# Three stages of a long transformer program: side steps split in the mixture, scaling moved in the quantised stage, loop re-ordered in the selective stage

## What was changed

In the mixture, the clearing of the sorted buffer is moved ahead of the stage (its zeros into a spare place), the sorted rows are loaded in parts of 2, 6 and 7 blocks instead of 5, 5 and 5, the up weights of a block are asked for before the down weights of the block before it, and the first block's rows are turned once one of the four shared additions is done. ScalarE's Ln and two Exps of a background job are put behind three successive blocks instead of behind one. In the quantised stage the scaling by the inverse is moved from VectorE to ScalarE, the limiting stays on VectorE behind the three outputs of the up products. In the selective stage two input products move from VectorE to GpSimd, GpSimd's gate steps go behind the job's input instead of ahead of it, and the job numbers of the side steps change.

```diff
@@ mixture: background steps of ScalarE (wkv_exp, wkv_log, wkv_invert are the three operations of wkv_scalar)
+        unit, part = divmod(s - 3, 4)
+        if unit >= 0 and part == 0:
+            wkv_log(k, e, 2 + unit)
+        if unit >= 0 and part == 1:
+            wkv_invert(k, e, 2 + unit)
+        if part == 2 and 0 <= unit < 3:
+            wkv_exp(k, e, 3 + unit)
-        if s < m.BLOCKS:
-            step(background, 6)
@@ mixture: VectorE (a job's last product after the fourth batch's scans, not the second's)
-    background = wkv_vector(k, e, [(2, 0), (2, 1), (3, 0), (3, 1)])
+    background = wkv_vector(k, e, [(2, 0), (2, 1), (3, 0), (3, 1)], 3)
@@ mixture: clearing, in top1_ahead_sync instead of top1_sync; memset in linear_pool
+    e.wait_ge(*k["m0_zeroed"].at(1))
+    e.dma_start(m.sorted..., m.zero...).then_inc(k["m0_cleared"].up(16), 16)
@@ mixture: rows
+    PARTS = 0, 2, 8, BLOCKS
-    for i in range(3):
-        s = slice(5 * i, 5 * i + 5)
-        e.dma_start(m.xst[:, s, :], ...)
+    top1_rows_sync(k, e, 0)
+    e.wait_ge(*k["m0_x_turned"].at(1))
+    top1_rows_sync(k, e, 1)
     for s in range(m.BLOCKS):
+        if s == 2:
+            top1_rows_sync(k, e, 2)
@@ mixture: weights (GpSimd)
-    for s in range(m.BLOCKS):
-        ... wgu[s] ... wd[s]
+    for s in range(m.BLOCKS + 1):
+        ... wgu[s] ... wd[s - 1]
@@ mixture: TensorE
+    e.wait_ge(*k["m0_shared_added"].at(1))
+    turn_x(0)
     e.wait_ge(*k["m0_shared_added"].at(4))
-    turn_x(0)
@@ quantised: VectorE
-    e.tensor_scalar(src, src, st[:, 1, c:c + 1], ROUND, ALU.mult, ALU.add)
@@ quantised: ScalarE, for the hidden values and for the rows
+            e.activation(x, x, ACT.Identity, scale=m.st[:, 1, 4 + tt % 4:5 + tt % 4], bias=k.eps_col(ROUND)).then_inc(k["q_hidden_scaled"].up(), 1)
+            e.activation(x, x, ACT.Identity, scale=m.st[:, 1, tt % 4:tt % 4 + 1], bias=k.eps_col(ROUND)).then_inc(k["q_rows_scaled"].up(), 1)
@@ selective: GpSimd (two products from VectorE; gates behind the input)
+        if n in (9, 11):
+            x = (n - 5) // 2
+            e.tensor_tensor(m.du[:, x, half(0)], m.dl[:, x, half(0)], m.u[:, x, half(0)], ALU.mult).then_inc(k["s_du"].up(), 1)
         e.tensor_tensor(m.bu[n % m.NBU][:, :, :], ...)
+        if n in m.GATE:
+            gate_part(m.GATE.index(n), True)
+        if n - 1 in m.GATE:
+            gate_part(m.GATE.index(n - 1), False)
@@ selective: job numbers
-    SKIP = [5, 7, 16, 19, 33, 35, 49, 52]
-    OUT = [7, 10, 19, 22, 35, 38, 52, 55]
-    GATE = [8, 12, 21, 25, 37, 40, 54, 57]
+    SKIP = [5, 7, 16, 20, 33, 36, 50, 53]
+    OUT = [8, 10, 21, 23, 36, 39, 53, 56]
+    GATE = [8, 12, 22, 26, 38, 41, 54, 57]
-    STEP = [23, 24, 27, 28, 29, 30, 31, 32]
+    STEP = [24, 25, 28, 29, 30, 31, 32, 33]
```

More of the change, by code:

```diff
@@ L23 @@
 SBUF = 229344
-EPS = {2.0 ** -23: 0, 1e-6: 1, 1e-5: 2, 1.0: 3, -ROUND: 4, 2.0 ** -23 * 1e-6: 5}
+EPS = {2.0 ** -23: 0, 1e-6: 1, 1e-5: 2, 1.0: 3, -ROUND: 4, 2.0 ** -23 * 1e-6: 5, ROUND: 6}
 SLOT = (0, 1, 0, 1, 0, 1, 2, 0)
@@ L81, in __init__ @@
         self.vecs = b("vecs", [P, d["vecs"].shape[1]])
-        self.eps = b("eps", [P, 6])
+        self.eps = b("eps", [P, 7])
         self.tf, self.gain = b("tf", [P, NB]), b("gain", [P, NB])
@@ L169, with wkv_vector @@
 WKV_STEPS = 24
-def wkv_vector(k, e, jobs):
+def wkv_vector(k, e, jobs, finish=1):
     for at, (l, ct) in enumerate(jobs):
@@ L190, in wkv_vector @@
                 yield
-            if b == 1 and at:
+            if b == finish and at:
                 wkv_finish(k, e, jobs[at - 1])
@@ L226, in wkv_finish, with wkv_exp, wkv_log, wkv_invert @@
     e.tensor_tensor(k.factors[SLOT[l]][:, ct, :], k.nb[j % 2][:, :], k.db[j % 2][:, :], ALU.mult).then_inc(k["factor_ready"].up(), 1)
+def wkv_exp(k, e, j):
+    e.wait_ge(*k["wkv_exponent"].at(j + 1))
+    e.activation(k.euk[:, :], k.euk[:, :], ACT.Exp).then_inc(k["wkv_euk"].up(), 1)
+def wkv_log(k, e, j):
+    db = k.db[j % 2]
+    e.wait_ge(*k["wkv_den"].at(j + 1))
+    e.activation(db[:, :], db[:, :], ACT.Ln).then_inc(k["wkv_logged"].up(), 1)
+def wkv_invert(k, e, j):
+    db = k.db[j % 2]
+    e.wait_ge(*k["wkv_logged"].at(j + 1))
+    e.activation(db[:, :], db[:, :], ACT.Exp, scale=-1.0).then_inc(k["wkv_inverse"].up(), 1)
 def wkv_scalar(k, e, jobs, parted=False):
@@ L683, in linear_pool @@
     m = k.linear
+    e.memset(k.top1.zero[:, :], 0.0).then_inc(k["m0_zeroed"].up(), 1)
     for v in m.v:
@@ L974, in __init__ @@
         self.s = [b(f"m0_s{i}", [P, HALF]) for i in range(4)]
+        k.at(k.spare_at)
+        self.zero = b("m0_zero", [P, C])
     def slots(self):
@@ L993, in top1_ahead_sync, with top1_rows_sync @@
     e.dma_start(m.revi[:, :, :], d["revi8"]).then_inc(k["load_m0_router"].up(16), 16)
+    e.wait_ge(*k["m0_zeroed"].at(1))
+    e.dma_start(m.sorted.rearrange("(s p) c -> p s c", p=P), m.zero[:, :].unsqueeze(1).to_broadcast([P, m.BLOCKS, C])).then_inc(k["m0_cleared"].up(16), 16)
+def top1_rows_sync(k, e, i):
+    m, a, b = k.top1, k.top1.PARTS[i], k.top1.PARTS[i + 1]
+    e.dma_start(m.xst[:, a:b, :], m.sorted[a * P:b * P, :].rearrange("(s p) c -> p s c", p=P)).then_inc(k[f"load_m0_x{i}"].up(16), 16)
 def top1_sync(k, e):
@@ L1066, in top1_shared_add @@
 def top1_shared_add(k, e, part):
-    for c in range(CT):
-        for h in range(NH):
+    for h in range(NH):
+        e.wait_ge(*k["m0_shared_down"].at(4 * part + 3 + h))
+        for c in range(CT):
             o = k.XT[:, c, half(h)]
-            e.wait_ge(*k["m0_shared_down"].at(4 * part + 4))
             e.tensor_tensor(o, o, k.banks[c * NH + h][:, :], ALU.add).then_inc(k["m0_shared_added"].up(), 1)
@@ L1124, in top1_scalar @@
         e.activation(m.xtok[:, tt, :], banks[1 + tt // 2][:, tt % 2 * C:(tt % 2 + 1) * C], ACT.Copy, scale=m.gate[:, tt:tt + 1]).then_inc(k["m0_x_ready"].up(), 1)
-    background = wkv_scalar(k, e, [(2, 0), (2, 1), (3, 0), (3, 1)])
     for n in range(4):
         top1_shared_silu(k, e, n)
-        step(background, 2)
+        if n == 0:
+            wkv_exp(k, e, 2)
     def x_out(s):
@@ L1173, in top1_pool @@
     e.wait_ge(*k["m0_rows"].at(1))
-    for s in range(m.BLOCKS):
[L1175 to L1181, removed]
+    for s in range(m.BLOCKS + 1):
+        if s < m.BLOCKS:
+            if s >= m.NG:
+                e.wait_ge(*k["m0_up"].at(s - m.NG + 1))
+            at = bass.IndirectOffsetOnAxis(ap=m.row_at[:, s:s + 1], axis=0)
+            e.indirect_dma_start(m.wgu[s % m.NG][:, :], None, d["m0_gu"], at).then_inc(k[f"load_m0_up{s % m.NG}"].up(16), 16)
+        o = s - 1
+        if o >= 0:
+            if o >= m.ND:
+                e.wait_ge(*k["m0_down"].at(o - m.ND + 1))
+            at = bass.IndirectOffsetOnAxis(ap=m.row_at[:, o:o + 1], axis=0)
+            e.indirect_dma_start(m.wd[o % m.ND][:, :], None, d["m0_down"], at).then_inc(k[f"load_m0_down{o % m.ND}"].up(16), 16)
     for i in range(m.NX):
@@ L1222, in turn_x @@
     def turn_x(s):
-        e.wait_ge(*k[f"load_m0_x{s // 5}"].at(16))
+        e.wait_ge(*k[f"load_m0_x{sum(s >= a for a in m.PARTS[1:3])}"].at(16))
         if s:
@@ L2485, in quantise, with quantise_limit @@
     e.wait_ge(k.v_steps.sem, k.v_tick())
[L2486 to L2489, removed]
+    e.reciprocal(st[:, 1, c:c + 1], st[:, 0, c:c + 1]).then_inc(done.up(), 1)
+def quantise_limit(k, e, src, done):
     e.tensor_scalar(src, src, ROUND + 127.0, ROUND - 127.0, ALU.min, ALU.max).then_inc(done.up(), 1)
@@ L2519, in quantised_vector @@
             e.wait_ge(k.v_steps.sem, k.v_tick())
-            quantise(k, e, m.st, m.tmp[i][:, :], 4 + tt % 4, k["q_hidden"])
+            quantise_inverse(k, e, m.st, m.tmp[i][:, :], 4 + tt % 4, k["q_hidden_inverse"])
+        tt = n - 1
+        if 0 <= tt < TT:
+            e.wait_ge(*k["q_rows_out"].at(tt + 1))
+            quantise_inverse(k, e, m.st, m.xt[tt % 2][:, :], tt % 4, k["q_rows_inverse"])
         tt = n - 3
@@ L2526, in quantised_vector @@
                 e.scalar_tensor_tensor(m.g[i][:, c:c + w], banks[b][:, 0:w], m.st[:, 0, tt % 4:tt % 4 + 1], m.sb[:, c:c + w], ALU.mult, ALU.mult).then_inc(k["q_up_out"].up(), 1)
+        tt = n - 4
+        if 0 <= tt < TT:
+            e.wait_ge(*k["q_hidden_scaled"].at(tt + 1))
+            quantise_limit(k, e, m.tmp[tt % 2][:, :], k["q_hidden"])
         tt = n - 1
         if 0 <= tt < TT:
-            e.wait_ge(*k["q_rows_out"].at(tt + 1))
-            quantise(k, e, m.st, m.xt[tt % 2][:, :], tt % 4, k["q_rows_rounded"])
+            e.wait_ge(*k["q_rows_scaled"].at(tt + 1))
+            quantise_limit(k, e, m.xt[tt % 2][:, :], k["q_rows_rounded"])
     condition_vector(k, e, 6, 0)
@@ L2561, in quantised_scalar @@
         if 0 <= tt < TT:
[L2562 to L2565, removed]
+            x = m.tmp[tt % 2][:, :]
+            e.wait_ge(*k["q_hidden_inverse"].at(tt + 1))
+            e.activation(x, x, ACT.Identity, scale=m.st[:, 1, 4 + tt % 4:5 + tt % 4], bias=k.eps_col(ROUND)).then_inc(k["q_hidden_scaled"].up(), 1)
+        tt = n - 1
```

(38 more changed lines are left out.)

32 lines of the change are left out of this document (8 added, 24 removed).

## The computation

```python
# condition: bidirectional scans over the side input (numerator / denominator), times sigmoid(x)
_, (nf, df) = lax.scan(step, init, (ekv_t, ek_t)); _, (nb, db) = lax.scan(step, init, (ekv_t, ek_t), reverse=True)
num, den = nf + nb - ekv + euk * vf, df + db - ek + euk      # euk = exp(min(u + k, 30))
base = sigmoid(r) * (num / maximum(den, 1e-8))

# layer 0 feed-forward: top-1 mixture of 8 experts (F = 512) and one shared expert
xs = x * sigmoid(top1 logit)
out = silu_mul(xs @ w_gate_up[e]) @ w_down[e] + silu_mul(x @ shared_gate_up) @ shared_down

# layer 2 feed-forward: rows and hidden values quantised to int8 range (hidden width 704)
s = max(max(abs(row)) / 127, 1e-8);  q = clip(round(row / s), -127, 127)

# layer 3 attention: selective scan, 512 channels x 16 states, over time
h[t] = exp(-delta[t] * A) * h[t-1] + delta[t] * u[t] * B[t];   y[t] = sum(h[t] * C[t]) + D * u[t]
```

## Where the time went without the edit

| what | us |
|---|---|
| time, median of 3 (lowest, highest) | 1716.08 (1714.81, 1717.12) |
| profiled execution: its time, its span | 1716.67, 1715.4 |
| TensorE busy (share of the span) | 1517.7 (88%) |
| VectorE busy | 1220.5 (71%) |
| ScalarE busy | 872.2 (51%) |
| GpSimd busy | 354.6 (21%) |
| mixture, 200 to 285 us: TensorE / VectorE / ScalarE busy | 74.45 / 58.55 / 40.93 of 85 |
| the same stretch: DMA rate | 253 GB/s |
| ScalarE's second side session in the mixture, first table load to the next Silu | 246.71 to 253.70 |
| starts of Silu in two undisturbed blocks | 265.83, 271.65 |
| up products of eight matmuls behind the third side session; of the first blocks' | 6.71; 6.28, then 3.67 |
| ScalarE's idle time before a down output's copy, per block | 1.09 |
| the last side session and the first shared products after it | 303.73 to 308.53; 313.53 |
| quantised stage, 1112 to 1187 us: TensorE / VectorE / ScalarE busy | 50.23 / 59.90 / 33.44 of 75 |
| start of two successive hidden products on VectorE there | 1143.92 and 1151.20 |
| scaling of 256 columns there, VectorE, one | 0.35 |
| selective loop: first scan starts, last scan starts | 1233.8, 1463.0 |

### One profiled run, no edit

The page is one execution under the profiler, slowest core; times in us unless marked ns, Lnnn a source line. Parts: engine busy times, 40 slices in busy tenths (PEclk is TensorE's granted clock), DMA queues, the critical chain, the costliest instruction groups (busy, mean ns, idle before and its releaser), DMA issues. The chain is left out here.

```text
span 1715.4 us, 16508 instructions
## 1 busy us (share of the span) xinstructions
PE 1517.7 (88%) x5258; PEld 827.2 (48%) x5258; DVE 1220.5 (71%) x1989; ACT 872.2 (51%) x1586; POOL 354.6 (21%) x226
## 2 busy tenths in 40 slices
PE   4997789789899999977999999766888798899998
PEld 1565355448644444434555555323333333467776
DVE  8586477347456447588898988476988999756665
ACT  5554254356423213267888888345856544334443
POOL 1000432224001001000000000000277878113331
PEclk8998899989999999989999999765899999999999
DMA  2002675252110000022121212002000000111110
GB/s 83 1 1 69 233 245 198 66 98 43 68 82 0 0 16 0 9 79 74 25 76 26 76 26 92 12 20 81 0 1 0 1 0 0 42 41 50 48 51 25
DMA packets 45851, 88.22 MB, mean 51 GB/s; under 512 B 10082, under 2 KB 27444, under 8 KB 43462
## 3 DMA queue, kind: packets, MB, share of 16 engines
q1 hardware_dynamic: 40678, 61.48, 12.4%
q0 software_dynamic: 5088, 25.69, 4.4%
HBM read 70.49 MB, written 7.22 MB: 45 GB/s over the span
## 5 line engine op out<-in xcount | busy, mean ns | idle before, releaser
L2957 POOL TENSOR_TENSOR s_bu<-s_rep,s_du 128x1024 f32<-128x1024 f32 x64 | 150.8, 2358 | 561.6 <-ACT s_rep L2825 522.1
L2769 DVE TENSOR_TENSOR_SCAN s_bu<-bank,s_bu 128x1024 f32<-128x1024 f32 x64 | 146.0, 2282 | 10.4 <-ACT bank L2841 6.1
L159 PE MATMUL bank<-e_xs,e_wsp 128*128 128x512 f32 x528 | 127.7, 391 | 0.7 <-issue 0.7
L3054 PE MATMUL bank<-s_bu,ident 128*128 128x512 f32 x256 | 127.1, 620 | 0.6 <-DVE s_dl L2725 0.2
L159 PEld LDWEIGHTS bank<-e_xs,e_wsp 128*128 128x128 f32 x528 | 99.1, 188 | 22.8 <-issue 1.9
L2841 ACT ACTIVATE bank<-s_dl,s_an 128x510 f32<-128x510 f32 x128 | 82.6, 684 | 51.4 <-DVE s_bu L2769 51.3
L159 PE MATMUL bank<-r_am,r_b 128*128 128x512 f32 x240 | 106.0, 592 | 1.4 <-DVE r_am L1722 1.4
L1780 ACT ACTIVATE r_sl<-bank 128x512 f32<-128x512 f32 x28 | 16.7, 597 | 133.1 <-PE bank L159 133.0
L3168 DVE TENSOR_TENSOR e_s<-e_s,bank 128x512 f32<-128x512 f32 (+1 forms) x50 | 34.4, 688 | 69.7 <-ACT e_s L3300 69.7
L159 PE MATMUL bank<-conditioned,g_wqk 128*128 128x512 f32 x160 | 78.1, 613 | 4.1 <-ACT g_th L2222 3.8
L3300 ACT ACTIVATE e_s<-bank 128x512 f32<-128x512 f32 (+1 forms) x50 | 30.0, 599 | 97.1 <-PE bank L159 97.1
(11 more groups left out here) (518 smaller groups left out, 3545.5 us busy)
## 6 DMA issues: line engine op xcount, KB each, us to landing
g_turn<-g_q SPq DMA_DIRECT2D x64, 128.0 KB, 2.3
e_wgu<-in_e_gu SPq DMA_DIRECT2D x22, 256.0 KB, 2.7
b_vw<-b_values SPq DMA_DIRECT2D x48, 64.0 KB, 3.3
e_wd<-in_e_down SPq DMA_DIRECT2D x22, 128.0 KB, 2.6
r_w<-in_r_w SPq DMA_DIRECT2D x3, 896.0 KB, 8.0
g_wqk<-in_g_qk SPq DMA_DIRECT2D x4, 640.0 KB, 3.9
g_wgv<-in_g_gv SPq DMA_DIRECT2D x4, 640.0 KB, 4.0
g_wo<-in_g_wo SPq DMA_DIRECT2D x4, 512.0 KB, 3.5
```

Of the source, the lines that this page charges most:

```text
L159: last = e.matmul(out, lhs, rhs, start=start and n == 0, stop=stop and n == len(pairs) - 1, skip_group_check=True)
L2769: e.tensor_tensor_scan(b, flat(k.pairs[n % 2][:, :, :]), b, 0.0, ALU.mult, ALU.add).then_inc(k["s_scanned"].up(), 1)
L2957: e.tensor_tensor(m.bu[n % m.NBU][:, :, :], m.rep[:, 2 * np:2 * np + 2, :], m.du[:, et, half(h)].unsqueeze(1).to_broadcast([P, 2, HALF]), ...
L3054: summed = e.matmul(banks[6][:, :], k.ident[:, :], m.bu[(n - 1) % m.NBU][:, i, :], start=np == 0 and i == 0, stop=np == m.NP - 1 and i == ...
```

## A guess before measuring

TensorE was taken to pace the mixture, VectorE the quantised stage and selective loop. 1716 - 22 (mixture) - 5 (quantised) - 3 (selective) = 1686 us, range 1679 to 1699 us.

## Timing with the edit

New time over old: 0.983, so faster.

In the comparison that belongs to the forecast the changed kernel took 1684.87 us (median of 4, 1684.12 to 1686.12), the kernel before 1716.35 us; the ratio is 0.983, 95% interval 0.9815 to 0.9845. The forecast was 1686 us, 1679 to 1699. The total came out almost as forecast, but two of the terms that it was added up from did not, and a loss in untouched stages made up for them.

A forecast was written before the change was run, and what follows sets the result against it.

The forecast's parts named there:

- Mixture, forecast -22: Mixture, paced by TensorE: earlier rows and weights and ScalarE's split session remove 27 us, 5 given back: -22 us.
- The sessions: Mixture: three ScalarE sessions stall and slow TensorE; splitting them saves 13 us, plus 4 us before the shared products.
- The wait for the first rows and the slower matmuls behind it: Mixture start: earlier clearing, two blocks first and earlier weights save 8 us of the wait and 2.5 us of clock.
- the give-back of 5 us: Mixture: 5 us lost to small delays in eleven sessions and a weight stream that must run near 300 GB/s.
- Quantised stage, forecast -5: VectorE is full at 7.28 us a tile; scalings go to ScalarE, 1 us on six or seven tiles, less hops: -5 us.
- Selective stage, forecast -3: Selective loop: VectorE's operations fill 222.5 of 233 us, so only some waits and one product can go: -3 us.
- The rival: Mixture: eleven sessions each hold TensorE 1 us and slow its clock 2 us, 33 against 28; about 1721 us; slower 0.02.

## Review

### Why the total was right and the terms were not

**Main cause of the measured gain.** ScalarE's logarithm and two exponentials used to stand behind one block of the mixture and kept it away for 7.0 us; split over three blocks, each piece with its table loads takes 3.66 us and fits between two Silus. Put into the kernel before by itself the split took the mixture from 176.5 to 156.1 us and the time from 1714.88 to 1696.58 us; taken out of the changed kernel it made the mixture 20.3 us longer. Of these some 20 us, 17.8 stand in the loop over the blocks in both directions (96.5 against 78.7 us). The other gains: the selective stage 10.0 us, the smaller first part of the rows 8.1 us (measured by making the parts equal again), the scaling on ScalarE 7.3 us.

**Mixture, forecast -22, measured -28.7.** The mechanism was right, and so were its two gains. The sessions were put at 13 + 4 = 17 us and gave 17.8. The wait for the first rows and the slower matmuls behind it were put at 10.5 us together; up to the fourth block the changed kernel was 9.7 us faster in the recorded profile and 11.2 in the later one. Equal parts of the rows brought back 8.1 us of this, the clearing put back only 1.0, which is within what the same start varies by. The term that was mis-sized is the give-back of 5 us for eleven small delays and a tight weight stream: it was nothing. ScalarE's idle time of 2.85 + 1.09 us in a block holds 3.66 us, and no up product waited for a weight. Another 1.2 us came behind the blocks, from a cause that no run isolates.

**Quantised stage, forecast -5, measured -7.3.** Here the size was off. The forecast took 1 us on six or seven tiles, from the two operations of 0.59 and 0.35 us, less 1.5 us or so at fill and drain. From one hidden product to the next it was 7.28 us in the middle of the stage and is 6.00 now, 1.28 less. The forecast left out that each dependent operation has a wait: the scaling, which waits for the reciprocal, started 0.20 us after it; the step that follows now doesn't wait and starts 0.08 us after it, twice a tile. The seven distances between the eight tiles shrank by 7.9 us in all, and the fill grew by 0.65 us. With the scaling put back alone the stage was 7.1 us longer.

**Selective stage, forecast -3, measured -10.0.** This is the step that failed. The forecast added the durations of the two VectorE operations of a job, 2.28 + 1.20 us, times 64, to 222.5 of the loop's 233 us, and concluded that hardly any waiting was left. The rows of the page that it used gave 10.4 + 2.9 us of idle time before these two operations, more than the 10.5 us that its sum leaves. The timeline of the kernel before (start, length, operation), in a stretch without waits:

```profile
1449.75 2.28 DVE L2769 TENSOR_TENSOR_SCAN s_bu<-bank,s_bu 128x1024 f32<-128x1024 f32 x1
1451.95 1.19 DVE L2777 TENSOR_TENSOR s_bu<-s_bu,bank 128x1024 f32<-128x1024 f32 x1
1453.06 2.28 DVE L2769 TENSOR_TENSOR_SCAN s_bu<-bank,s_bu 128x1024 f32<-128x1024 f32 x1
```

From scan to scan it is 3.31 us, not 3.48: in the records each operation starts about 0.08 us before the end of the one ahead of it. From the first scan to the last there are 63 such distances, 208.5 us, and the loop took 229.2 there, so there were some 21 us of side steps and waits, not 10.5. The change took 9.4 of them. Shown for both halves: with GpSimd's gates ahead of the inputs again the stage was 7.2 us longer, a scan waiting 3.40 us for an input behind a gate that waited for a tanh; with the old job numbers it was 7.4 us longer, a scan waiting 2.33 us for decays behind a table load.

**What was not forecast: 13.4 us given back in untouched stages.** Most of it, 10.9 us, is the granted clock. In the recorded execution the banded attention took 131.9 instead of 124.5 us because TensorE, busy, ran at 0.50 of full speed for about 13 us, and the feed-forward behind it took 267.7 instead of 264.2 us with some 7 us at 0.50. The same kernel in a later series ran both stretches at 1.00 and took 124.5 and 264.2 us; its executions spread from 1670.17 to 1686.39 us. The Trainium skill ("TensorE: Matmul & The Clock Gate", Part 1) calls the slow stretch at a kernel's start run-variable in one and the same kernel; the start is not what these traces compare, but stretches in the middle of the kernel vary in the same way here. The forecast of 1686 us was hit by luck: terms that were 16 us too small met a fall of the clock, and 2.5 us more elsewhere, that nobody had reckoned with. Against that later series the forecast would have been 11 us too high, outside its range at 1675.19 us. What makes the clock fall in some executions is open. Matmuls put into two of TensorE's waits sped up the next projections (1.98 and 1.88 us instead of 3.78 and 2.64), so waits do have a part right behind them; but in the second stretch TensorE was busy all the time in the ten microseconds before the fall. Two added sigmoids, meant to shift the banded attention by 2.2 us, moved its projections by 0.6 us in the kernel before and not later at all in the changed one, so they settle nothing. Why the profiles of the kernel before show neither fall stays open too.

**The rival** (each of eleven split sessions still holds TensorE up) is refuted: in the loop of the changed kernel the up products start without a gap behind the sessions and take 3.60 us, and the loop is 17.8 us shorter than before.

### What to carry to other kernels

Split a long errand of a helper engine into pieces that fit its idle time in one round, even if each piece then brings two table loads of its own. For the room that is left on a saturated engine take the distance from start to start of its operations in a stretch without waits, not the sum of their durations: 0.17 us a job hid 11 us here. In a strictly ordered queue, put a step that waits for another engine behind the step that feeds the bottleneck, and compare untouched stages too before believing that a total confirms a forecast.

### What was not expected of the hardware

- The same instructions of a stage without any edit ran at a granted clock of 0.50 or 1.00 in different executions of one kernel, 131.9 against 124.5 us; three other kernels of this study (in the profiles of the session in one piece, the equal row parts and the old job numbers) had 131.9 to 132.1 us too, the others 123 to 126 us. A second stretch, in the feed-forward behind it, fell too with TensorE busy throughout: 267.6 to 267.9 us in six profiles, 264.2 to 264.3 in the others.
- A table load is 1.28 us and the operation behind it starts at once: 246.71 load, 248.00 operation, 249.08 load, 250.37 Silu. The Trainium skill ("ScalarE: Activation LUTs", What ACT_TABLE_LOAD costs) adds about 1.38 us of drain to each switch, 2.66 us in all. No such time is seen here: two switches with an operation of 1.06 us took 3.66 us, not the 6.4 us that would follow (an estimate from the page: 2 x 2.66 + 1.06). By that figure the split would not have fitted into the 2.85 + 1.09 us.
- With the up and down weights of a block asked for together, the loads of rows took 5.4 to 17.2 us to land beside the indirect weight loads (7.3 to 14.0 in the changed kernel), and TensorE stood still for 7.89 us for the second part of the rows. One profile shows this.
